# Attention block with a sparse mask on eight cores: shifted probabilities by DMA, a normalisation shift kept as a bias, work moved between engines

**Profiler page.** One profiled execution on the slowest core, in us unless ns is written; L12 is line 12 of the kernel. 1 busy time (PEld: TensorE's weight loads), 2 busy tenths in 40 slices (PEclk: granted clock), 3 DMA queues, 4 the chain that ended last, 5 costly groups with the idle time before them and its releaser, 6 DMA issues.

```text
span 81.7 us, 1363 instructions; the slowest of 8 cores (78.2 to 81.7 us)
## 1 busy us (share of the span) xinstructions
PE 70.9 (87%) x482; PEld 55.2 (68%) x482; DVE 60.0 (73%) x161; ACT 31.9 (39%) x59; POOL 41.8 (51%) x55
## 2 busy tenths in 40 slices
PE   4994869999970499999999999999999996989960
PEld 1331856787940489864876779968988994769830
DVE  1256015899989992899999664999997759688940
ACT  0605576727993059724142252400040051464110
POOL 2051360692499009905990069928999994420000
PEclk9999996599999555899999999999999999999998
DMA  1889999983310000000000000000000000000033
GB/s 14 248 193 272 287 323 319 320 270 110 92 31 5 0 8 0 0 0 4 0 8 0 0 0 0 0 0 8 0 0 4 0 0 0 0 0 8 4 128 128
DMA packets 5274, 5.69 MB, mean 70 GB/s; under 512 B 1161, under 2 KB 4370, under 8 KB 5266
## 3 DMA queue, kind: packets, MB, share of 16 engines
q1 hardware_dynamic: 4306, 4.54, 18.1%
q10 hardware_dynamic: 960, 1.05, 5.1%
HBM read 5.06 MB, written 0.52 MB: 68 GB/s over the span
## 4 chain that ended last, share of the span: by engine, by line
DVE 34%; POOL 21%; DMA 13%; PE 11%; issue 10%; ACT 5%; SPq 2%; POOLq 1%; DVEq 0%; ACTq 0%
DMA xs<-in_x 13%; POOL prod L365 11%; DVE xhat L575 10%; DVE prod L655 9%; DVE bn L567 4%; POOL rstd L314 3%; POOL xs L343 3%; PE pQ L1049 2%; PE pA L906 2%; ACT hT_hi L435 2%; PE pQ L1062 2%; POOL prod L373 2%; DVE hT_lo L599 2%; ACT keys_back L415 2%; DVE gabs L639 1%
## 5 line engine op out<-in xcount | busy, mean ns | idle before, releaser
L365 POOL TENSOR_TENSOR prod<-probs,vals 128x512 f32<-128x512 f32 x8 | 8.8, 1121 | 6.8 <-DVE probs L683 6.8
L358 POOL TENSOR_TENSOR prod<-queriesT,keys_back 128x512 f32<-128x512 f32 (+1 forms) x6 | 7.1, 1197 | 7.2 <-ACT keys_back L415 7.2
L697 DVE TENSOR_TENSOR prod<-pS,vals 128x512 f32<-128x512 f32 x15 | 9.1, 681 | 0.0
L567 DVE BATCH_NORM_STATS2 bn<-xs 128x6 f32<-128x256 f32 x12 | 4.3, 413 | 5.8 <-DMA xs<-in_x 5.8
L655 DVE TENSOR_TENSOR prod<-pQ,keys_own 128x512 f32<-128x512 f32 x14 | 8.5, 681 | 0.0
L313 POOL TENSOR_TENSOR vareps<-mv,lnc 128x2 f32<-128x2 f32 (+2 forms) x7 | 1.4, 206 | 13.2 <-DVE mv L570 13.2
L1006 PE MATMUL pQ<-circ_sb,prod 128*128 128x128 f32 x66 | 8.1, 274 | 0.0
L575 DVE TENSOR_SCALAR xhat<-xs,mv,rstd 128x256 f32<-128x256 f32 x8 | 7.6, 1004 | 0.6 <-POOL rstd L314 0.6
L1006 PEld LDWEIGHTS pQ<-circ_sb,prod 128*128 128x128 f32 x66 | 7.4, 142 | 0.3 <-DVE prod L697 0.2
L906 PE MATMUL pA<-hT_lo,wqkv_hi 128*128 128x512 f32 x12 | 4.2, 483 | 3.6 <-DVE hT_lo L599 3.6
L840 PE MATMUL pS<-warm_sb 128*128 128x512 bf16 x16 | 5.9, 553 | 1.2 <-DVE warm_sb L785 1.2
(11 more groups left out here) (145 smaller groups left out, 178.9 us busy)
## 6 DMA issues: line engine op xcount, KB each, us to landing
xs<-in_x SPq DMA_DIRECT2D x2, 512.0 KB, 11.1
wmodT_sb<-in_wmodT SPq DMA_DIRECT2D x1, 1024.0 KB, 13.6
xs<-in_x SPq DMA_DIRECT2D x2, 256.0 KB, 4.2
wmod_sb<-in_wmod ACTq DMA_DIRECT2D x1, 512.0 KB, 7.1
wqkv_sb<-in_wqkv ACTq DMA_DIRECT2D x2, 256.0 KB, 9.4
wqkv_sb<-in_wqkv SPq DMA_DIRECT2D x1, 256.0 KB, 10.9
wproj_sb<-in_wproj SPq DMA_DIRECT2D x1, 256.0 KB
wbase_sb<-in_wbase SPq DMA_DIRECT2D x1, 256.0 KB
```

Of the source, the lines that this page charges most:

```text
L358: ins = g_.tensor_tensor(dst[:, :, a:b], queriesT[:, :, h * PW + a:h * PW + b], keys, ALU.mult)
L365: g_.tensor_tensor(prod[h][k][:, :].rearrange("p (a d) -> p a d", d=DH), probs[h][:, k, :].unsqueeze(2).broadcast_to([P, PH, DH]), values_ ...
L567: ins = v.bn_stats(bn[:, i, t, :], src[:, t, :])
L697: v.tensor_tensor(prod[h][k][:, :].rearrange("p (a d) -> p a d", d=DH), pr.unsqueeze(2).broadcast_to([P, PH, DH]), values_at(h, k), ALU.mult)\
```

**Old kernel.**

| what | us |
|---|---|
| time, median of 2 runs (range) | 83.17 (82.97 to 83.36) |
| the profiled execution: time, and its span on the slowest core | 83.47, 81.7 |
| busy PE / DVE / ACT / POOL | 70.9 / 60.0 / 31.9 / 41.8 |
| stretch 28 to 34 us: PE busy, granted clock | 6.00, 0.57 |
| ACT's pass over the whole transposes (L441), groups 1 and 0 | 1.44, 1.42 |
| DVE gate columns (L637 to L645) | 41.4 to 43.7 |
| POOL waits for probabilities, twice | 4.9, 1.9 |
| POOL products L358 and L365, median of one | 1.28, 1.06 |
| PE shift_probs, first and second half | 1.65, 1.91 |
| issue of one load on the SP queue | about 0.45 |

**Task.**

```python
sa, ca, ga, sb, cb, gb = (silu(c) @ wmod).reshape(...)      # per batch; ga, gb kept at least 0.25 from zero
h = layernorm(x) * (1 + ca) + sa
q, k, v = (h @ W_qkv + b_qkv)                               # 16 heads of 16
attn = softmax(where(mask, q @ k.T * 0.25, -inf)) @ v       # mask: distances 0, 1, 2, 4, ..., 1024
x = x + ga * (attn @ W_proj + b_proj)
h = layernorm(x) * (1 + cb) + sb
x = x + gb * (h @ base_W.T + base_b + shared LoRA + the two best of six routed LoRAs)
```

**Change tried.**

- The shift `sa` is no longer added to the transposed tokens. It goes into biases (TensorE multiplies it with the weights, `bias_columns`; VectorE adds, `biases`). So hT_hi is only a scaled copy; ScalarE's pass over the whole transpose goes, and hT_lo is one VectorE operation. VectorE makes hT_hi of one half of groups 2 and 1, and one of the three rounded weights.
- ScalarE normalises slots 0 to 3 (group 0), and VectorE the second two own slots.
- The probabilities are shifted by seven DMAs for each half, from one tile to another. The two `presum` additions go, and GpSimd takes distance 0 of the values' products and two more of the scores'.
- The order changes: both halves' scores are one stretch; the gate columns come earlier; the weights are scaled between GpSimd's two kinds of products.

```diff
 V_ROUNDS = [(n, n + 4) for n in range(4)]
 P_ROUNDS = [(8, 10), (9, 11)]
 
-QK_P = [(0, 3), (0, 7), (1, 8), (0, 8), (0, 9), (0, 10), (0, 11), (1, 9), (1, 10), (1, 11)]
+QK_P = [(0, 3), (0, 7), (1, 3), (1, 7), (0, 8), (0, 9), (0, 10), (1, 8), (0, 11), (1, 9), (1, 10), (1, 11)]
 QK_V = [(h, k) for h in range(PARTS) for ks in V_ROUNDS for k in ks if (h, k) not in QK_P]
 
-PV_ORDER = [[0, 8, 1, 2, 3, 9, 4, 5, 6, 11, 7], [0, 8, 1, 2, 9, 3, 4, 5, 6, 11, 7]]
-PRESUMMED = [9, 10]
-PV_V = list(range(NV))
-PV_P = list(range(NV, ND))
+PV_ORDER = [[0, 8, 9, 1, 10, 2, 11, 3, 4, 5, 6, 7], [0, 8, 9, 1, 10, 2, 11, 3, 4, 5, 6, 7]]
+PV_V = list(range(1, NV))
+PV_P = [0] + list(range(NV, ND))
 
 
 LN_SLOTS = [(BACK_SLOTS, PT), (BACK_SLOTS + PT, PT), (OWN, OWN), (0, OWN)]
@@ -81,9 +80,11 @@
 LNS = LN_FIRST + NPC
 SPLIT = [1, 0, 2]
 MC = 4 * HALVES
-LN_DONE = {2: 2, 1: 3, 0: 4}
-WARM = 16
-HOLD = 6
+BY_ACT = [0, 3]
+BY_DVE = [1, 2]
+HI_V = [(2, 1), (1, 1)]
+HI_A = [(2, 0), (1, 0), (0, 0), (0, 1)]
+WARM = 20
 
 
...
                 first, n = LN_SLOTS[i]
                 sp.dma_start(xs[:, first:first + n, :], x_v[:, first:first + n, :]).then_inc(ld_x[i], 16)
 
+            def load_weights(n):
+                sp.dma_start(wqkv_sb[:, :, n * D:(n + 1) * D], wqkv_v[:, :, n * D:(n + 1) * D]).then_inc(ld_w[n], 16)
+
             load_x(0)
+            sp.dma_start(circ_sb[:, 0:P], circ[:, 0:P]).then_inc(ld_ident, 16)
             load_x(1)
-            sp.dma_start(circ_sb[:, 0:P], circ[:, 0:P]).then_inc(ld_ident, 16)
             sp.dma_start(bqkv_sb[:, :], bqkv).then_inc(ld_bias, 16)
             load_x(2)
-            sp.dma_start(wqkv_sb[:, :, 2 * D:3 * D], wqkv_v[:, :, 2 * D:3 * D]).then_inc(ld_w[2], 16)
+            load_weights(0)
             load_x(3)
+            load_weights(2)
             sp.dma_start(wmodT_sb[:, :, :], wmodT.rearrange("(c p) n -> p c n", p=P)).then_inc(ld_modT, 16)
             for dst, src in ((circ_sb[:, P:2 * P], circ[:, P:2 * P]), (sel_sb[:, :, :], sel), (mask_sb[:, :], mask),
                              (maskrow_sb[:, :, :], maskrow)):
...
+            sp.wait_ge(const_done, 3 + PARTS + PARTS)
+            for h in range(PARTS):
+                sp.wait_ge(probs_done, h + 1)
+                for k in range(1, NV):
+                    sp.dma_start(pshift[h][0:P - SHIFT[k], k - 1, :], probs[h][SHIFT[k]:P, k, :])\
+                        .then_inc(shifted[h][k], 16)
             for i, (h, t, n) in enumerate(PIECES):
                 sp.wait_ge(out_done, i + 1)
                 sp.dma_start(out_v[:, h * PT + t:h * PT + t + n, :], out_sb[i][:, :, :]).then_inc(stored, 16)
...
             g_.memset(lnc[:, 0, :], EPS).then_inc(const_done, 1)
             g_.memset(lnc[:, 1, :], -0.5).then_inc(const_done, 1)
             g_.memset(keys_own[:, :, 0:PAD], 0.0).then_inc(const_done, 1)
             for h in range(PARTS):
                 g_.memset(lora[h][:, :, NG:NG + 1], 1.0).then_inc(const_done, 1)
-            pool.wait_ge(const_done, 3 + PARTS)
+            for h in range(PARTS):
+                g_.memset(pshift[h][:, :, :], 0.0).then_inc(const_done, 1)
+            pool.wait_ge(const_done, 3 + PARTS + PARTS)
             own_norm(0)
-            own_norm(1)
+            other_norm(1)
             weights_rest(SPLIT[0])
+            weights_rest(SPLIT[1])
             other_norm(2)
-            weights_rest(SPLIT[1])
             weights_rest(SPLIT[2])
-            other_norm(3)
+            own_norm(3)
             for h, k in QK_P:
                 qk_product(h, k)
-            pv_products(0, PV_P[:3])
-            presum(0)
-            pv_products(0, PV_P[3:])
-            pv_products(1, PV_P[:3])
             pool.wait_ge(gates_done, 1)
             pool.wait_ge(ld_scaled, 64)
             scale(wproj_sb[:, :, :], HALVES, 0)
-            presum(1)
             gated_bias()
             residual_bias(0)
-            pv_products(1, PV_P[3:])
+            pv_products(0, PV_P)
+            pv_products(1, PV_P)
             residual_bias(1)
-            second_norm(0)
             scale(wbase_sb[:, :, :], HALVES, 1)
             g_.tensor_tensor(wup_sb[:, :], wup_sb[:, :], gates[0:NG + 1, 1, :], ALU.mult).then_inc(scaled_done, 1)
+            second_norm(0)
             second_norm(1)
             second_norm(2)
 
...
                 act.wait_ge(modT_done, 1)
-                for k in range(HALVES):
+                for k in [k for i, k in HI_A if i == g]:
                     act.wait_ge(hT_full, HALVES * GROUPS.index(g) + k + 1)
-                    s.activation(hT_hi[:, k, g * CW:(g + 1) * CW], pT[k][:, :], ACT.Identity,
-                                 bias=modT[:, 0, 0, k:k + 1], scale=modT[:, 0, 1, k:k + 1]).then_inc(hi_done, 1)
-
-            def hT_whole(g):
-
-                for k in range(HALVES):
-                    s.activation(pT[k][:, :], pT[k][:, :], ACT.Identity,
-                                 bias=modT[:, 0, 0, k:k + 1], scale=modT[:, 0, 1, k:k + 1]).then_inc(whole_done, 1)
+                    s.activation(hT_hi[:, k, g * CW:(g + 1) * CW], pT[k][:, :], ACT.Copy,
+                                 scale=modT[:, 0, 1, k:k + 1]).then_inc(hi_a, 1)
 
             def weights_hi(n):
 
                 act.wait_ge(ld_w[n], 16)
                 at = slice(n * D, (n + 1) * D)
-                s.activation(wqkv_hi[:, :, at], wqkv_sb[:, :, at], ACT.Copy).then_inc(whi_done, 1)
+                s.activation(wqkv_hi[:, :, at], wqkv_sb[:, :, at], ACT.Copy).then_inc(whi_a, 1)
 
...
 
             act.dma_start(cT_sb[:, :], cT).then_inc(ld_c, 16)
             act.dma_start(wmod_sb[:, :, :], wmod.rearrange("(k p) n -> p k n", p=P)).then_inc(ld_mod, 16)
-            load_weights(1)
-            load_weights(0)
+            act.dma_start(wqkv_sb[:, :, D:2 * D], wqkv_v[:, :, D:2 * D]).then_inc(ld_w[1], 16)
             act.wait_ge(ld_c, 16)
             s.activation(silu[:, 0, :], cT_sb[:, :], ACT.Exp, scale=-1.0).then_inc(expc_done, 1)
             normalise_own(0)
-            normalise_own(1)
             weights_hi(1)
             hT_part(2)
-            weights_hi(0)
-            hT_whole(2)
             weights_hi(2)
             keys_out(2)
             queries_copy()
             hT_part(1)
-            hT_whole(1)
             queries_biased()
             values_out(2, 0)
+            normalise_own(3)
             keys_out(1)
             hT_part(0)
-            hT_whole(0)
             values_out(2, 1)
             keys_out(0)
             values_out(1, 1)
+            gates_out()
             scores_out(0)
             values_out(1, 0)
             exponentials(0)
+            scores_out(1)
             values_out(0, 0)
-            scores_out(1)
             values_out(0, 1)
             exponentials(1)
-            gates_out()
             attention_out(0)
             attention_out(1)
             attention_out(2)
...
 
             def normalise_slots(i):
                 first, n = LN_SLOTS[i]
-                dve.wait_ge(rstd_done, i - 1)
-                normalise(i, xhat[:, first:first + n, :], xs[:, first:first + n, :], n).then_inc(xhat_done, 1)
+                dve.wait_ge(rstd_done, BY_DVE.index(i) + 1)
+                normalise(i, xhat[:, first:first + n, :], xs[:, first:first + n, :], n).then_inc(xhat_v, 1)
 
             def negated_means(i):
                 n = LN_SLOTS[i][1]
                 dve.wait_ge(stats_done, i + 1)
                 v.tensor_scalar(nmean[:, i, 0:n], mv[:, i, 0:n, 0], -1.0, None, ALU.mult).then_inc(nmean_done, 1)
 
+            def hT_part(g):
+
+                dve.wait_ge(modT_done, 1)
+                for k in [k for i, k in HI_V if i == g]:
+                    dve.wait_ge(hT_full, HALVES * GROUPS.index(g) + k + 1)
+                    v.tensor_scalar(hT_hi[:, k, g * CW:(g + 1) * CW], pT[k][:, :], modT[:, 0, 1, k:k + 1], None,
+                                    ALU.mult).then_inc(hi_v, 1)
+
             def hT_rest(g):
 
                 for k in range(HALVES):
-                    dve.wait_ge(whole_done, HALVES * GROUPS.index(g) + k + 1)
+                    dve.wait_ge(*hi_ready(g, k))
                     at = slice(g * CW, (g + 1) * CW)
-                    v.tensor_tensor(hT_lo[:, k, at], pT[k][:, :], hT_hi[:, k, at], ALU.subtract).then_inc(lo_done, 1)
+                    v.scalar_tensor_tensor(hT_lo[:, k, at], pT[k][:, :], modT[:, 0, 1, k:k + 1],
+                                           hT_hi[:, k, at].bitcast(F32), ALU.mult, ALU.subtract).then_inc(lo_done, 1)
+
+            def weights_hi(n):
+
+                dve.wait_ge(ld_w[n], 16)
+                at = slice(n * D, (n + 1) * D)
+                v.tensor_copy(wqkv_hi[:, :, at], wqkv_sb[:, :, at]).then_inc(whi_v, 1)
+
+            def biases(i, first, last, src):
+                dve.wait_ge(bias_full, i)
+                dve.wait_ge(ld_bias, 16)
+                v.tensor_tensor(bias_sb[:, first:last], src[:, first:last], bqkv_sb[:, first:last], ALU.add)\
```

(181 more changed lines are left out.)

22 lines of the change are left out of this document (9 added, 13 removed).

**Predicted.** It took two waits as bounds: TensorE's for the low part, and VectorE's scores and gate columns before softmax; GpSimd closed attention. Products ending 7.5 us earlier (8.5 less about 1), tail unchanged, gave 76.3 us, range 73.6 to 80.0.

**Outcome.** New time over old: 1.0794, so slower.

| | before | changed |
|---|---|---|
| time, median us (lowest to highest) | 83.25 (82.7 to 88.68, 10 runs) | 90.83 (89.28 to 91.2, 11 runs) |
| span of the profiled execution on its slowest core | 81.7 | 88.6 |

The changed kernel is slower: the ratio of the times is 1.0794, with a 95% interval of 1.073 to 1.0858. 76.3 us had been forecast.

What follows compares the result with a forecast made beforehand.

Steps and rivals of the forecast that it cites:

- the attention stage: Values' products: GpSimd closed the chain until 64.1 us; without sums and TensorE shifts, both engines finish products near 55.5.
- The transfers: Attention stage: seven DMAs of 0.45 us issue replace TensorE's shifts of 1.65 and 1.91 us, landing about 2 us later.
- The way to a slower end that the forecast named: Both halves' shifted transfers land 6 to 8 us after issue, TensorE at half clock through attention and tail: about 86 us.
- The half clock: Risk for TensorE: four transposes cost about 0.9 us against 0.6 of VectorE's product; gain shrinks by 2 to 4 us.
- the lost filling work: Counterargument: TensorE loses work that filled the time between scores and attention; at half clock the gain shrinks 2 to 4 us.
- The front: Up to the first softmax: fewer VectorE products and moved gate columns start it 4.5 to 5.5 us earlier, near 38.5.
- The wait of 3.58 us for the low part: TensorE stands still 3.58 us until VectorE forms the middle group's low part; moving normalisation to ScalarE should free VectorE earlier.
- VectorE's 4.23 us of normalising: VectorE normalises the last group of older tokens for 4.23 us beside GpSimd; the change gives this to ScalarE.
- the middle group's keys: Front: expected about 2.5 us earlier, since VectorE goes straight on to the low part.
- The second softmax: Attention stage: it covers the first half's products, and the first half's products cover the second half's; no separate size given.
- GpSimd's part: Attention stage: GpSimd drops two sums (2.6 us), gains two products (2.1 us), and weights fill idle waits of 4.9 and 1.9 us.
- 7.5 us off 83.17: Products of both engines end near 55.5 instead of 63 to 64: 8.5 us less about 1 us delay at the front.

**Why the prediction was wrong.**

The forecast was 76.3 us, faster than 83.25 with a chance of 0.92. The time was 90.83 us.

**Main cause.** The change moves the shifted probabilities from PSUM to SBUF. VectorE's product with the values then has both inputs in SBUF, beside a GpSimd that works on SBUF, and takes about 1.38 us instead of 0.68; its fourteen products take 15.5 us (9.68 and 5.83 for the two halves, slowest core) instead of 8.6 (4.28 and 4.27, with the input in PSUM again). Three runs show it. With the shift given back to TensorE, in PSUM, and all else as changed, the kernel took 84.30 us. With that same TensorE shift and a copy of its result from PSUM to SBUF, 0.36 us a half, it took 92.18 us, with no DMA in it. The DMA shift alone, put into the kernel before, took it from 83.5 to 91.84 us. That GpSimd is the other party is read from the trace of the changed kernel and not from a run of its own: once GpSimd has ended, at 67.9 us, the same products take 0.68 us.

**The step that failed first** was the attention stage: TensorE loses the shifts, DMAs replace them, and both engines finish their products near 55.5 us. On the slowest core VectorE began its last product at 70.8 us. The step priced the shift's way and not its destination, and kept the 0.6 us of a VectorE product that were read from products with an input in PSUM. The trace of before had the warning, in the instructions that write `prod` (min/median/max in ns):

```profile
L365 POOL TENSOR_TENSOR prod<-probs,vals x8: 1052/1058/1565, 47.6 to 63.1; 128x512 f32<-128x512 f32 x8
```

That kernel has one product of VectorE with both inputs in SBUF, the first, at 47.56 us, and GpSimd starts its own first at 47.61 us. This is the one that took 1565 ns; the other seven took 1052 to 1063. So it was held for 0.5 us, which fits VectorE's one product from `probs`. Fourteen such products were to come. The Trainium skill states the rule, in "SBUF — State Buffer", section "Who interferes with whom": a VectorE instruction with two SBUF inputs contends with a GpSimd instruction that reads SBUF, and one with at most one SBUF input does not, outside VectorE's two-port performance modes. With that rule the traces of these products agree: beside GpSimd 684 ns with an input in PSUM, 1.38 us without.

**The transfers** were no cause. On the slowest core the eight of fourteen whose landing is on record landed 1.8 to 2.7 us after issue, where 2 us were forecast, and VectorE did not idle before a product. Their issue was priced too low: 0.66 us at the median instead of 0.45, 5.5 us for the seven of a half. The way to a slower end that the forecast named, late transfers in both halves, did not occur. The Trainium skill, "DMA: Bandwidth & Descriptors", section "Anatomy of one DMA — SWDGE (gpsimd) path", puts the fixed cost of a DMA that GpSimd issues at about 2.0 us; the landings measured here, of transfers issued by SyncE, are near it, 1.8 us at the median.

**The half clock** in the attention stage, which the forecast had named as a risk, came (0.66 from 64 to 68 us on the slowest core) after TensorE had waited for slow products: it was busy for 1.58 of the 4 us before, and 5.2 us of waiting lie before its value transposes in all. On six other cores it was 0.50 from 60 to 64 us. It was a consequence: with the products in PSUM the clock stayed at 1.00 from 52 to 68 us. Nor was it the lost filling work alone, as the forecast had it: in the kernel whose TensorE does the shifts and whose products read the copy in SBUF it fell too, to 0.50 from 64 to 68 us. But it had a cost of its own, since from 65.7 us on the chain that ended last runs over TensorE: twelve transposes took 2.82 us there, and the same number at full clock 1.31. So up to 1.5 us of the end on that core, by an estimate from these two rows, is the clock's; no run takes it alone.

**The front** was forecast to bring the first softmax to 38.5 us, 4.5 to 5.5 us earlier; it came at 43.2, against 41.5 before (medians of the cores; the forecast had read the slowest core, with 43.6 before). The wait of 3.58 us for the low part and VectorE's 4.23 us of normalising went, as forecast. But the middle group's keys, forecast 2.5 us earlier, began to leave ScalarE at 29.4 us instead of 28.3 (medians). What failed is that the step asked when VectorE and GpSimd would be ready, and did not add up TensorE. From the second own transposes to the softmax the chain of the slowest core runs over TensorE but for 3.9 us of VectorE and 0.9 us of ScalarE, and the bias columns lie on it: without those of keys and queries (a kernel that leaves out their part of the shift) the softmax began 2.3 us earlier and the kernel took 81.87 instead of 84.30 us. The new load order, with the identity matrix ahead of the second half of the own tokens, set the transposes back from 11.2 to 12.6 us; put back in the changed kernel it gave 1.2 us (89.59).

**The second softmax** started at 47.9 us, no earlier than before. Since the change also puts all fourteen products behind it, VectorE's began at 52.6 us, where in the kernel before the first had begun at 45.5. Even at full speed, with the input in PSUM, the last one starts at 60.9 us, against 59.8 before.

**GpSimd's part** was right in kind and too large in size. Without the two sums and with the weights in between, its last product started at 57.3 us instead of 61.0 once nothing slowed it, where an end near 55.5 had been forecast. That gain does not reach the end either: with the products in PSUM the chain runs over TensorE through the whole attention stage, with the two shifts of 1.48 us in it.

The account: from 76.3 to 90.83 us are 14.5 us; 6.5 are the place of the operand with all that follows from it, the half clock too (90.83 - 84.30; 5.5 by the executions that a ratio compares), 2.4 the bias columns of keys and queries (84.30 - 81.87, from two chips, whose kernels before took 83.5 and 83.76 us), about 1.2 the load order. The other 4.4 us or so are TensorE's work in the front and VectorE's late start of the products, as the traces suggest; no run isolates them, and the gain of the load order did not show clearly on top of TensorE's shift (times of 82.05 to 85.78 us). The forecast's own terms do not close either: 7.5 us off 83.17 are 75.7 us and not 76.3.

**What to carry to other kernels.**

Before you move an operand, ask which memory each reader will read it from afterwards, and what GpSimd does in that stretch: beside a working GpSimd a VectorE product with one input in PSUM kept 0.68 us here, and with both in SBUF it took twice that (1.38 us) and slowed GpSimd too (1.46 us for 1.03). Compare rows of one operation and shape that differ in the operand's place, and look at the longest of a group beside its median. And when a wait of an engine goes away, add up that engine's own work before you take the whole wait as a gain.

**What the runs showed of the hardware.**

- Two engines in turn: while both ran their value products on SBUF, five of GpSimd's took 7.30 us and seven of VectorE's 9.68 us, so 1.46 and 1.38 us each; apart they take 1.03 and 0.61 us from start to start.
- A normalisation is held too, though it reads only one wide input from SBUF, so counting inputs is not enough. In the kernel before four tiles took VectorE 4.23 us: three of them 1.35 to 1.37 us each beside GpSimd's products, which end at 26.55 us, and the last, begun at 26.62 us, 0.40 us. Four tiles of this shape took 1.38 us in the changed kernel, where GpSimd had only operations on 128x4 elements then. All eight of before (min/median/max in ns):

```profile
L575 DVE TENSOR_SCALAR xhat<-xs,mv,rstd x8: 401/1348/1389, 16.3 to 26.6; 128x256 f32<-128x256 f32 x8
```

- One-column products aren't free. At a granted clock of 0.69 eight took 1.26 us, at 0.50 eight took 1.70 us and at 1.00 eight took 0.95 us, and the sixteen made the kernel 2.4 us slower.
